# First layer norm: inverse deviations, shifts and R's two halves moved to GpSimd, moments seven batches ahead on DVE

### What is the reference?

```python
def _layernorm(x, axis=-1, eps=1e-05):
    m = jnp.mean(x, axis=axis, keepdims=True)
    v = jnp.var(x, axis=axis, keepdims=True)
    return (x - m) / jnp.sqrt(v + eps)

xn = _layernorm(x)                                     # x: (16, 512, 128)
z = jnp.einsum('bth,eh->bet', xn, w_in) + b_in[None, :, None]   # 256 channels, then a causal convolution
s = _L0_attn_ref(xn, ...)                              # uses z
g = _silu(_L0_ffn_ref(xn, ...))                        # uses xn with its second half shifted by one token
x = x + s * g
...                                                    # a second layer of the same plan
```

### What does the change do?

GpSimd now works out inverse deviations and shifts (`root`), with the same three Newton steps, each as four plain operations, and copies XS into R's halves. The first guess comes from one operation on the integers instead of two. DVE only takes moments, now seven batches ahead and in front of the batch's Z instead of behind it, and writes Z. ACT keeps norm and the copy into XS. The order on GpSimd is: both memsets, root(0), root(1), R of batches 0 to 3, root(2), R of 4 to 7, root(3), R of 8 to 15. ACT's copy of batch b into XS waits, as before, until R of batch b - 2 is written.

```diff
--- before.py
+++ after.py
@@ -118,8 +118,8 @@
         self.st, self.mv = sb("a_st", [128, 2, NT, 6]), sb("a_mv", [128, 2, 4, NT, 2])
         self.vt, self.rs, self.tmp = sb("a_vt", [128, 16]), sb("a_rs", [128, 2, 16]), sb("a_tmp", [128, 16])
         self.x_in = [k.sem(f"norm_x{i}") for i in range(8)]
-        self.normed, self.turned, self.copied, self.proj, self.spread, self.zdone, self.zero, self.scales = (
-            k.sem(f"norm_{n}") for n in ("normed", "turned", "copied", "proj", "spread", "zdone", "zero", "scales"))
+        self.normed, self.turned, self.copied, self.proj, self.spread, self.zdone, self.stated, self.scales = (
+            k.sem(f"norm_{n}") for n in ("normed", "turned", "copied", "proj", "spread", "zdone", "stated", "scales"))
         self.shift = sb("a_shift", [128, 2, 16])
         self.Z5 = Z[:, :].rearrange("p (h c b) -> p h c b", c=5, b=NB)
 
@@ -129,12 +129,47 @@
                        self.x[b].rearrange("(c p) h -> p c h", p=128)).then_inc(self.x_in[b % 8], 16)
 
     def gpsimd(self, g):
-        g.e.memset(self.Z5[:, :, 0, :], 0.0).then_inc(self.zero, 1)
+
+        g.step(g.e.memset(self.Z5[:, :, 0, :], 0.0))
+        g.settle()
+        g.step(g.e.memset(self.R[64:128, :, 0:1], 0.0))
+        g.settle()
+
+        def root(q):
+            mv = self.mv[:, q % 2].rearrange("p b c s -> p (b c) s")
+            x, y, t, shift = self.vt[:, :], self.rs[:, q % 2, :], self.tmp[:, :], self.shift[:, q % 2, :]
+            g.wait_ge(self.stated, q + 1)
+            g.wait_ge(self.normed, 4 * q - 4)
+            g.step(g.e.tensor_scalar(x, mv[:, :, 1], 1e-5, None, ALU.add))
+            g.settle()
+            g.step(g.e.tensor_scalar(y.bitcast(I32), x.bitcast(I32), -0.5, 1597463007.0, ALU.mult, ALU.add))
+            for _ in range(3):
+                g.settle()
+                g.step(g.e.tensor_tensor(t, y, y, ALU.mult))
+                g.settle()
+                g.step(g.e.tensor_tensor(t, t, x, ALU.mult))
+                g.settle()
+                g.step(g.e.tensor_scalar(t, t, -0.5, 1.5, ALU.mult, ALU.add))
+                g.settle()
+                g.step(g.e.tensor_tensor(y, y, t, ALU.mult))
+            g.settle()
+            g.step(g.e.tensor_tensor(shift, mv[:, :, 0], y, ALU.mult))
+            g.settle()
+            g.e.tensor_scalar(shift, shift, -1.0, None, ALU.mult).then_inc(self.scales, 1)
+            g.wait_ge(self.scales, q + 1)
+
+        root(0)
+        for b in range(NB):
+            if b % 4 == 0 and b + 4 < NB:
+                root(b // 4 + 1)
+            g.wait_ge(self.copied, b + 1)
+            g.e.tensor_copy(tiles(self.R[0:64, b, 0:T]), tiles(self.XS[0:64, b % 2, :])[:, :, ::-1])
+            g.e.tensor_copy(tiles(self.R[64:128, b, 1:T + 1]),
+                            tiles(self.XS[64:128, b % 2, :])[:, :, ::-1]).then_inc(self.spread, 1)
+            g.wait_ge(self.spread, b + 1)
 
     def vector(self, v):
         xin, st, mv = self.xin, self.st, self.mv
-        v.step(v.e.memset(self.R[64:128, :, 0:1], 0.0))
-
         def stat(b):
             q, j = b // 4, b % 4
             v.wait_ge(self.x_in[b % 8], 16 * (b // 8 + 1))
@@ -143,27 +178,23 @@
             v.settle()
             v.wait_ge(self.normed, 4 * q - 4)
             for c in range(NT):
-                v.step(v.e.bn_aggr(mv[:, q % 2, j, c, :], st[:, b % 2, c, :]))
+                ins = v.e.bn_aggr(mv[:, q % 2, j, c, :], st[:, b % 2, c, :])
             if j == 3:
-                v.settle()
-                v.step(v.e.tensor_scalar(self.vt[:, :], mv[:, q % 2].rearrange("p b c s -> p (b c) s")[:, :, 1],
-                                         1e-5, None, ALU.add))
-                rsqrt_steps(v, self.rs[:, q % 2, :], self.vt[:, :], self.tmp[:, :], 0, 11)
-                v.settle()
-                v.e.scalar_tensor_tensor(self.shift[:, q % 2, :], mv[:, q % 2].rearrange("p b c s -> p (b c) s")[:, :, 0],
-                                         -1.0, self.rs[:, q % 2, :], ALU.mult, ALU.mult).then_inc(self.scales, 1)
-
-        for b in range(6):
+                ins.then_inc(self.stated, 1)
+            else:
+                v.step(ins)
+
+        for b in range(7):
             stat(b)
         v.wait_ge(self.params[0], self.params[1])
         for b in range(NB):
+            if b + 7 < NB:
+                stat(b + 7)
             v.wait_ge(self.proj, b + 1)
             for j in range(2):
                 v.e.tensor_tensor(self.Z5[:, :, 1 + 2 * j:3 + 2 * j, b].rearrange("p h c -> p c h"),
                                   self.k.ps[:, 2 + 2 * (b % 2) + j, :].rearrange("p (c h) -> p c h", c=2),
                                   bc(self.bin_b[:, :], (1, 2)), ALU.add).then_inc(self.zdone, 1)
-            if b + 6 < NB:
-                stat(b + 6)
 
     def tensor(self, pe):
         ps = self.k.ps
@@ -191,7 +222,7 @@
             pe.e.matmul(ps[:, 6, :], self.ident, self.R[:, 0, 0:T], start=True, stop=True)
 
     def scalar(self, a):
-        XS, R = self.XS, self.R
+        XS = self.XS
 
         def norm(b):
             q, j = b // 4, b % 4
@@ -217,13 +248,9 @@
                 norm(b + 2)
             if b + 1 < NB:
                 copy(b + 1)
-            a.wait_ge(self.copied, b + 1)
-            a.e.copy(tiles(R[0:64, b, 0:T]), tiles(XS[0:64, b % 2, :])[:, :, ::-1])
-            a.e.copy(tiles(R[64:128, b, 1:T + 1]), tiles(XS[64:128, b % 2, :])[:, :, ::-1]).then_inc(self.spread, 1)
 
     def over(self, lane):
 
-        lane.wait_ge(self.zero, 1)
         lane.wait_ge(self.zdone, 2 * NB)
         lane.wait_ge(self.spread, NB)
```

### Where does the old version spend its time?

How to read it: one execution, slowest core, us unless ns; L and a number is a source line. 1 busy time by engine, 2 the same in 40 slices (tenths; PEclk the granted TensorE clock), 3 DMA queues, 4 the chain that set the end, 5 groups by cost and what they waited for, 6 DMA issues and landing times.

```text
span 3047.1 us, 55764 instructions
## 1 busy us (share of the span) xinstructions
PE 2800.5 (92%) x20844; PEld 1520.0 (50%) x20844; DVE 2257.6 (74%) x4557; ACT 1815.1 (60%) x4783; POOL 1444.8 (47%) x1802
## 2 busy tenths in 40 slices
PE   5878999998997999998894999998999999999997
PEld 4745666665443666665441566665233333333332
DVE  6557998984668989895565666664888888888882
ACT  6325776765324777775333666653477776777776
POOL 0029989993228999895221111112234444344332
PEclk8999999999998999999996999999799999999999
DMA  6711111111000111111001110102434334334230
GB/s 154 169 63 25 26 38 26 26 38 26 22 5 15 34 30 26 38 26 38 1 0 56 52 42 28 42 18 72 131 83 118 107 89 117 94 107 118 76 86 16
DMA packets 165821, 173.55 MB, mean 57 GB/s; under 512 B 22124, under 2 KB 153366, under 8 KB 161046
## 3 DMA queue, kind: packets, MB, share of 16 engines
q1 hardware_dynamic: 156958, 162.66, 20.3%
q10 hardware_dynamic: 8592, 7.31, 0.7%
HBM read 85.27 MB, written 55.31 MB: 46 GB/s over the span
## 4 chain that ended last, share of the span: by engine, by line
PE 77%; DVE 9%; ACT 7%; issue 3%; POOL 2%; DMA 1%; ACTq 0%; POOLq 0%; SPq 0%; DVEq 0%
PE ps L1735 8%; PE ps L1725 7%; PE ps L104 7%; PE ps L1669 7%; PE ps L541 6%; PE ps L590 4%; PE ps L576 4%; PE ps L608 4%; PE ps L568 3%; PE ps L554 3%; PE ps L843 3%; PE ps L854 3%; PE ps L863 3%; PE ps L1087 2%; ACT l_pm L631 2%
## 5 line engine op out<-in xcount | busy, mean ns | idle before, releaser
L1918 DVE TENSOR_REDUCE h_mx<-ps 128x1 f32<-128x512 f32 x1024 | 648.3, 683 | 87.0 <-PE ps L1669 86.3
L1852 ACT ACTIVATE h_pt<-ps 128x512 f32<-128x512 f32 x1024 | 549.1, 601 | 204.2 <-PE ps L1725 202.5
L631 ACT ACTIVATE l_pm<-ps,l_nmx 128x128 f32<-128x128 f32 x1024 | 360.6, 377 | 204.8 <-DVE l_nmx L711 204.8
L1669 PE MATMUL ps<-h_ks,h_qs 75*128 75x512 bf16 x1024 | 397.9, 391 | 9.2 <-DVE h_mx L1918 4.7
L1725 PE MATMUL ps<-h_qs,h_ks 75*128 75x512 bf16 x1024 | 388.0, 384 | 2.8 <-ACT h_pt L1852 2.5
L516 POOL TENSOR_TENSOR l_t<-l_t 128x1024 f32<-128x1024 f32 x128 | 302.7, 2365 | 49.5 <-DVE l_t L702 49.5
L480 POOL TENSOR_TENSOR l_pm<-l_pm,l_rc 128x1024 f32<-128x1024 f32 x128 | 243.1, 1899 | 117.8 <-DVE l_rc L728 116.3
L541 PE MATMUL ps<-l_wq,R 128*128 128x512 f32 x512 | 249.0, 611 | 29.2 <-DVE l_t L702 29.1
L1735 PE MATMUL ps<-h_pt,h_va 128*32 128x512 f32 x2048 | 272.4, 604 | 0.0
L509 POOL TENSOR_TENSOR l_t<-l_t,l_inv 128x1024 f32<-128x1024 f32 x128 | 243.8, 1904 | 0.0
L1725 PEld LDWEIGHTS ps<-h_qs,h_ks 75*128 75x128 bf16 x1024 | 98.8, 98 | 284.2 <-ACT h_pt L1852 182.5
(11 more groups left out here) (214 smaller groups left out, 5773.4 us busy)
## 6 DMA issues: line engine op xcount, KB each, us to landing
qk_scratch<-h_part SPq DMA_DIRECT2D x96, 384.0 KB, 3.5
h_qs<-qk_scratch SPq DMA_DIRECT2D x16, 1152.0 KB
h_ks<-qk_scratch SPq DMA_DIRECT2D x16, 1152.0 KB
c_w<-in_taps SPq DMA_DIRECT2D x16, 1024.0 KB, 7.9
l_vs<-l_vt SPq DMA_DIRECT2D x32, 512.0 KB, 5.7
l_vs<-l_vt SPq DMA_DIRECT2D x32, 384.0 KB, 3.7
a_xin<-in_x SPq DMA_DIRECT2D x16, 256.0 KB, 5.6
s_scratch<-m_s ACTq DMA_DIRECT2D x16, 256.0 KB, 4.2
```

The source lines that it names most:

```text
L631: ins = a.e.activation(self.PM[:, k, w8, :], ps[:, 4 + half, 128 * (w8 % 4):128 * (w8 % 4) + 128], ACT.Exp, bias=self.nmx[:, k, w8:w8 + 1] ...
L1669: pe.e.matmul(self.k.ps[:, at % 3, :], self.QS[k][:, h, 128 * qt:128 * qt + 128], self.KS[k][:, h, :], start=True, stop=True).then_inc(sel ...
L1852: a.e.activation(self.PT[:, key % 2, j, n, :], ps[:, 3 + at % 3, :], ACT.Exp, scale=1.0 / math.sqrt(8.0)).then_inc(self.exp, 1)
L1918: v.e.tensor_reduce(self.mx[:, b % 2, u:u + 1], self.k.ps[:, at % 3, :], AX, ALU.max, negate=True).then_inc(self.maxed, 1)
```

### How long did it take before?

| what | value |
|---|---|
| median of 3 executions | 3045.24 us (3041.19 to 3048.21) |
| the profiled execution: its own time, its span | 3048.87 us, 3047.1 us |
| busy over the span | PE 92%, DVE 74%, ACT 60%, POOL 47% |
| mean granted TensorE clock | 0.966 of full speed |
| the convolution's first matmul (L274) starts | 84.75 us |
| busy from 20 to 80 us | PE 40.7, DVE 43.9, ACT 44.3, POOL 0.0 us |
| granted clock, 20 to 80 us, and 80 to 120 us | 0.83, and 1.00 |
| ACT's waits for the shifts (L202 for L153), first 86 us | 21.4 us in 4 waits, the longest 6.2 |
| DVE's waits for the projection (L162 for L186), first 86 us | 18.2 us in 7 waits, the longest 4.8 |
| loads into xin, 256 KB each | median 5.6 us from issue to landing |

### What was expected?

The prediction took the serial first 85 us, where DVE and ACT take turns, as what the change acts on: convolution near 76 instead of 84.8, gain 9 us less 1 for later loads and slower copies, so 3037 us, range 3030 to 3046.

### Did it help?

Run time stayed within half a per cent, down by 0.2%.

The changed kernel takes 3041.07 us in the median of 16 executions, against 3047.78 us for 16 of the kernel before: a ratio of 0.998 with a 95% interval of 0.9972 to 0.9988, which is 4 to 9 us, 6 in the middle. One of the sixteen executions of the changed kernel took 4108.11 us, at a mean granted clock of 0.649 where the others had 0.966 to 0.971, and is left out of the ratio. The profiled execution took 3041.0 us with a span of 3039.2 us.

The account below looks back on a forecast made before the run.

Parts of the forecast that it names:

- the sum: First stage: Z ends near 74 us, convolution begins near 76 instead of 84.8; gain 9 us, less 1, makes 8.
- DVE and ACT take turns: First 85 us: DVE's pace about 2.9 us a batch; otherwise ACT sets it, about 3.3, R copies 1.24 of that.
- ACT's wait for the shifts: First stage: every fourth batch DVE inserts the root chain and ACT idles 5.7 us; the change takes this away.
- 4.5 us for a root: GpSimd: sixteen steps of 0.2 us with about 0.09 between, against 2.7 on DVE; first root ends near 15.8, not 13.9.
- a copy of 512 elements: R copies on GpSimd: about 0.6 us each, estimated from 0.28 for 128 elements; 1.3 us a batch, under the pace.
- the catch: GpSimd's order: roots for batches 8 and 12 precede R(4) and R(8), delaying ACT; Z(6) near 45 us, Z(10) at 61.
- The way to slower: Reversed GpSimd copies of 1.9 us: 3.8 a batch, stage ending near 90 us, 3050 us total; slower given 0.11.
- both: First stage: ACT's 5.7 us idling every fourth batch and the R copies' 1.24 us a batch, both said to go.

### Why was the prediction right?

What bounds the stage, the four steps to the sum, and the total:

- It was said that DVE and ACT take turns, and that ACT's wait for the shifts goes away. Right, and the main cause of the outcome. Taking each batch's moments seven ahead and in front of its Z, with every operation left on its engine, starts the convolution at 71.20 us instead of 84.75, and cuts ACT's waits for the shifts from 21.4 to 7.1 us, of which 6.1 are the start of the stage. This part alone is worth 13.55 us; the changed kernel keeps 8.0 of them, since its convolution starts at 76.75. The 5.7 us that were said for a wait are the first of three in the middle of the stage; the other two are 4.7 and 4.8.
- It was said that GpSimd takes 4.5 us for a root against 2.7 on DVE, so that ACT starts 1.9 us later. The way is right and the size short: 4.8 us, and ACT 2.5 us later (16.50 against 13.97). The steps were priced at 0.2 us plus 0.09 between; the two-input ones took 0.22. The root also began 0.42 us later (11.67 against 11.25), as the moments before it ended 0.27 later and GpSimd started 0.18 after their end, which the sum had at nothing. With roots on GpSimd, the new order of the moments and R copies left on ACT the convolution starts at 73.42, 2.2 us later than with the order alone, so that moving the roots lost time.
- It was said that a copy of 512 elements takes GpSimd about 0.6 us. It takes 0.61. The Trainium skill, GPSIMD Engine Reference, section Elementwise, has 1.03 cycles an element for a loop that its reads and writes bound, and section Specifications a clock of 1.2 GHz; an estimate from that page is 0.44 us for 512 elements, without the dispatch, and the trace has 0.61 for the whole copy. The same page's Specifications say that GpSimd shares its SBUF interfaces with VectorE and contends with instructions that read two SBUF inputs. Z reads one of its two inputs from PSUM, and the trace shows no contention: 1023 ns against 1027 for Z, while copies ran beside it.
- It was said that the catch is GpSimd's order, which holds ACT's XS copies, so that the Z of batch 6 comes near 45 us and that of batch 10 near 61. Right: the copies for batches 6 and 10 waited 8.7 and 7.5 us for R, and the two Z came at 45.9 and 62.7. With two roots put one batch later in that order, and no other edit, the convolution starts at 70.84 instead of 76.75, so the catch is worth 5.9 us. The root for batches 8 to 11 was given 4 us, from 35 to 39, less than the 4.5 that a root was priced at; it ran from 35.26 to 40.05.
- The sum had the convolution near 76 us, a gain of 9, and took 1 us off for slower copies and later loads. Copies were not slower (0.61 us), and the first moments began only 0.26 us later (6.69 against 6.43), so this us stands where the roots' extra length should. The last Z ended at 75.3 where 74 was said, and the convolution followed 1.4 us behind it where 2 were allowed. So the forecast gain of 8 us meets the stage's 8.0 by luck within about 1 us. The median of the totals gave 6.7: 3041.07 us against a forecast of 3037, of which 2.5 us are that the kernel before has 3047.78 in sixteen executions where the three known ahead gave 3045.24.
- The way to slower, reversed copies of 1.9 us each, did not happen: they took 0.61.

One statement misleads although the sum held: that the change takes "both" away puts the R copies' 1.24 us a batch beside the waits, as if both were gains. Moving the R copies alone starts the convolution 1.33 us earlier, since ACT then waits 30.9 us for the shifts instead of 21.4; and added last, to the two other parts, it costs 3.33 us (73.42 to 76.75). Put in one after another, the order of the moments gained 13.55 us, the roots on GpSimd then lost 2.2 and the R copies on GpSimd 3.3, 8.0 in all; the 1.33 shows that a part's worth hangs on what is already there.

### What carries over to other kernels?

When an engine stalls for a value that another works out in between its bulk work, first try when that value is worked out: one batch earlier and ahead of the bulk operation was worth 13.6 us here with no work moved (the two were not tried apart), and moving the work gave 5.5 of them back. An engine that is given two jobs in one order couples them: a short copy behind a long chain holds whoever waits for the copy, so put the chain where its inputs are just ready and the copies that are due have gone ahead: that gained 5.9 us here, and moving the work still gained nothing over the order alone (70.84 against 71.20 us, one trace each). Work taken off an engine that waits can come back as longer waits, as 9.5 of 19.8 us did here; in a trace, compare the waits with the busy time before a gain is booked.

### What did the runs show of the hardware?

The totals of one kernel lie mostly on two levels some 8 to 10 us apart. Of 19 executions of the kernel before seven took 3038.84 to 3041.36 us, eleven 3046.64 to 3051.67 and one 3043.49; the change with two roots later has 3024.37 to 3025.6 and 3034.5 to 3035.08, at mean granted clocks of 0.974 and 0.969. The changed kernel parts less clearly: two executions near 3033.5, and thirteen from 3037.34 to 3043.6. The traces put the difference down to TensorE's granted clock, much later in the program. Busy time by stretch; columns: stretch, us, busy (instructions) of PE, PEld, DVE, ACT and POOL, granted clock, DMA share, GB/s. First the kernel before, then the one with the order of the moments alone:

```profile
20.00:85.00 65.00, 45.69 (x193) 35.45 (x193) 47.19 (x151) 46.12 (x98) 0.00 (x0) 0.84 0.46 106
700.00:800.00 100.00, 84.86 (x751) 48.98 (x750) 51.60 (x125) 43.67 (x155) 33.45 (x91) 0.95 0.14 36
1400.00:1500.00 100.00, 83.56 (x813) 49.77 (x812) 51.48 (x124) 46.34 (x170) 34.86 (x81) 0.95 0.09 20
2090.00:2190.00 100.00, 89.42 (x348) 40.52 (x348) 67.77 (x117) 29.50 (x52) 19.87 (x26) 0.78 0.38 107
```

```profile
20.00:85.00 65.00, 55.06 (x481) 44.17 (x480) 49.90 (x134) 50.61 (x102) 0.00 (x0) 0.97 0.64 143
700.00:800.00 100.00, 87.08 (x696) 48.32 (x701) 58.11 (x142) 42.03 (x133) 28.04 (x90) 1.00 0.09 27
1400.00:1500.00 100.00, 87.04 (x693) 47.86 (x698) 56.59 (x139) 41.25 (x132) 28.66 (x85) 1.00 0.05 10
2090.00:2190.00 100.00, 88.82 (x363) 31.96 (x362) 80.83 (x140) 36.61 (x68) 24.66 (x32) 0.83 0.43 114
```

In the first the clock falls to half, which is 1.2 GHz, near 754 us and near 1460 us, in code that keeps it in the second, and stays there longer near 2140 us. TensorE is 84 to 87% busy in these two stretches in both traces. Counting DVE's instructions back from the end of both traces, the second ran 13.5 us ahead where the first stood at 677 us, 17.7 ahead at 768, 21.5 at 1492 and 24.0 at 2218: two spells of 4.1 us each, and 2.5 more between 1492 and 2218. So the profiled execution with the R copies moved alone, which had no such spell at 754 or 1460 either, had a span 10.7 us shorter while its stage gained 1.3. The profiled executions of the kernel before and of the change had the same spells, which is why the span there follows the stage. The three profiled executions without the spells, of the order alone, of the R copies alone and of two roots later, lie on the lower level of their kernels, and those of the kernel before and of the roots with R copies back on ACT, which have them, on the upper. Compared level with level, the totals bear the stage out: against 3040.2 and 3048.58 us, the medians of the two levels of the kernel before, the order alone has 3026.08 and 3035.97, 14.1 and 12.6 us less where the stage gave 13.55, and two roots later 3024.86 and 3034.83, 15.3 and 13.8 less where it gave 13.9. The R copies moved alone have 3038.1 and 3047.75 (one execution), 2.1 and 0.8 less for 1.3. What decides on a spell was not tried; all kernels had executions of both kinds, so a gain of some us inside a program like this is better read from the stage than from a few totals.

A stall inside the stage also has its price in clock: after 5.56 us without a matmul the changed kernel's next eight took 3.78 us, where eight in the middle of steady work took 1.89. The kernel before has the same behind each of ACT's waits in the middle:

```profile
31.47 1.11 PE L104 MATMUL ps<-ident_s,a_xn 128*128 128x128 f32 x4 [6.15 <-ACT a_xn L202]
...
32.38 3.62 PE L186 MATMUL ps<-win_s,a_xs 128*128 128x256 f32 x8
```

DVE then waits 3.40 us for this slow batch before its Z at 36.03, and the moments and the next root, which stand behind that Z, come later by it. So a late root makes the next one late too, in part through the clock. The 13.55 us of the better order include this; its share was not tried apart. The length of the stall alone does not tell: with two roots later TensorE stood 2.76 us ahead of 43.05 and 2.73 ahead of 55.25, and the four transposes behind took 0.66 us the first time and 1.11 the second.
